# Edge loads between the first stores, a padded message table, and other places for three roots and six chunks in a two-layer graph kernel

## What was changed

The queue issued all edge loads (`src`, `dst`, types, weights) ahead of the first message store, and the weight loads in four parts behind the stores of tiles 0 to 3. Now `src` and `dst` are loaded behind the stores of tile 0, types and weights behind those of tile 1, and the other weights behind tiles 2 to 5. The message table has 3,200 rows for each type instead of 3,125, so the last tile's two stores have 128 rows instead of 53. The last output store is split into 48 and 5 rows. Three roots are placed after the gathers of chunks 2, 6 and 10 instead of 0, 4 and 7, and the one-hots and products of the first eight chunks stand at other places between the steps of the last two node tiles.

```diff
-    ZROW = 2 * NODES
+    REL_ROWS = NT * P
+    ZROW = 2 * REL_ROWS
...
-            for n, a in enumerate((src, dst, edge_type_2, edge_weight)):
-                e, c = (e_int[:, n], None) if n < 3 else (e_w, None)
+            def load_edges(n, a):
+                e = e_int[:, n] if n < 3 else e_w
...
-            def store_messages(t, rows):
+            def store_messages(t):
                 for r in range(2):
                     sp.wait_ge(s_yrow, t * 2 + (r + 1))
-                    sp.dma_start(msg_table[bass.ds(t * P + r * NODES, rows), :],
-                                 yrow[0:rows, r, :]).then_inc(s_ystored[r], 16)
-            for t in range(4):
-                store_messages(t, P)
-                for to, of in loads[t::4]:
-                    sp.dma_start(to, of).then_inc(s_wts, 16)
-            with sp.Fori(4, NT - 1) as t:
-                store_messages(t, P)
-            store_messages(NT - 1, LAST)
+                    sp.dma_start(msg_table[bass.ds(t * P + r * REL_ROWS, P), :], yrow[:, r, :]).then_inc(s_ystored[r], 16)
+            for t in range(6):
+                store_messages(t)
+                if t < 2:
+                    load_edges(2 * t, edges[2 * t])
+                    load_edges(2 * t + 1, edges[2 * t + 1])
+                else:
+                    for to, of in loads[t - 2::4]:
+                        sp.dma_start(to, of).then_inc(s_wts, 16)
+            with sp.Fori(6, NT) as t:
+                store_messages(t)
...
-            sp.dma_start(out[(NT - 1) * P:NODES, :], f_o[0][0:LAST, 0, :]).then_inc(l_stored[0], 16)
+            even = LAST // 16 * 16
+            sp.dma_start(out[(NT - 1) * P:(NT - 1) * P + even, :], f_o[0][0:even, 0, :]).then_inc(l_stored[0], 16)
+            sp.dma_start(out[(NT - 1) * P + even:NODES, :], f_o[0][even:LAST, 0, :]).then_inc(l_stored[0], 16)
...
-                    for after, w in ((0, NT - 3), (4, NT - 2), (7, NT - 1)):
+                    for after, w in ((2, NT - 3), (6, NT - 2), (10, NT - 1)):
                         if c == after:
                             root(w)
...
@@ VectorE
                 chunk_one_hot(0)
+                chunk_one_hot(1)
                 finish_scale(w - 1)
                 cell_c(w)
                 cell_h(w)
                 own_part(w - 1)
-                chunk_one_hot(1)
-                residual(w)
                 chunk_one_hot(2)
-                w = NT - 1
-                cell_c(w)
-                cell_h(w)
-                finish_scale(w - 1)
-                own_part(w - 1)
                 chunk_one_hot(3)
                 residual(w)
                 chunk_one_hot(4)
+                w = NT - 1
+                cell_c(w)
+                finish_scale(w - 1)
+                cell_h(w)
+                own_part(w - 1)
+                chunk_one_hot(5)
+                chunk_one_hot(6)
+                residual(w)
+                chunk_one_hot(7)
                 finish_scale(w)
                 own_part(w)
-                chunk_one_hot(5)
                 pairs(0, 0)
                 pairs(0, 1)
@@ TensorE
                 gates(w)
+                chunk(0)
+                chunk(1)
                 turn1(w - 1)
-                chunk(0)
                 mlp1(w)
+                chunk(2)
                 g_product(w - 1)
                 mlp2(w)
-                chunk(1)
                 mlp3(w)
                 w = NT - 1
                 gates(w)
-                chunk(2)
+                chunk(3)
+                chunk(4)
                 turn1(w - 1)
                 mlp1(w)
                 g_product(w - 1)
                 mlp2(w)
-                chunk(3)
+                own_rows(1)
+                chunk(5)
                 mlp3(w)
-                chunk(4)
-                own_rows(1)
+                chunk(6)
                 turn1(w)
-                chunk(5)
+                chunk(7)
                 g_product(w)
...
-                chunk(6)
                 for h in range(2):
                     build(0, h)
-                chunk(7)
                 chunk(8)
```

More of the change, by code:

```diff
@@ L70, in sem @@
             return ctx.enter_context(nc.semaphore(name))
-        msg_table = nc.dram_tensor("msg_table", [2 * NODES + 1, D], F32).ap()
+        msg_table = nc.dram_tensor("msg_table", [2 * REL_ROWS + 1, D], F32).ap()
         g_table = nc.dram_tensor("g_table", [NT * P, D], F32).ap()
@@ L430, in _ @@
             assert len(loads) == N_WTS
+            edges = (src, dst, edge_type_2, edge_weight)
             sp.dma_start(msg_table[ZROW:ZROW + 1, :], zeros[0:1, :]).then_inc(s_zrow, 16)
-            def store_messages(t, rows):
+            def store_messages(t):
                 for r in range(2):
                     sp.wait_ge(s_yrow, t * 2 + (r + 1))
-                    sp.dma_start(msg_table[bass.ds(t * P + r * NODES, rows), :],
-                                 yrow[0:rows, r, :]).then_inc(s_ystored[r], 16)
-            for t in range(4):
-                store_messages(t, P)
-                for to, of in loads[t::4]:
-                    sp.dma_start(to, of).then_inc(s_wts, 16)
-            with sp.Fori(4, NT - 1) as t:
-                store_messages(t, P)
-            store_messages(NT - 1, LAST)
+                    sp.dma_start(msg_table[bass.ds(t * P + r * REL_ROWS, P), :], yrow[:, r, :]).then_inc(s_ystored[r], 16)
[9 more added lines that the diff above has]
+                store_messages(t)
             def store_g(w):
@@ L479, in _ @@
             sp.wait_ge(l_out, NPT)
-            sp.dma_start(out[(NT - 1) * P:NODES, :], f_o[0][0:LAST, 0, :]).then_inc(l_stored[0], 16)
-            sp.wait_ge(l_stored[0], 16 * (NPT // 2 + 1))
+            even = LAST // 16 * 16
+            sp.dma_start(out[(NT - 1) * P:(NT - 1) * P + even, :], f_o[0][0:even, 0, :]).then_inc(l_stored[0], 16)
+            sp.dma_start(out[(NT - 1) * P + even:NODES, :], f_o[0][even:LAST, 0, :]).then_inc(l_stored[0], 16)
+            sp.wait_ge(l_stored[0], 16 * (NPT // 2 + 2))
             sp.wait_ge(l_stored[1], 16 * (NPT // 2))
@@ L996, in edge_columns @@
                     step(dve.tensor_scalar(isr[:, r, :], typT[:, :], float(r), None, ALU.is_equal))
-                    step(dve.scalar_tensor_tensor(out=isr[:, r, :], in0=srcT[:, :], scalar=float(r * NODES - ZROW),
+                    step(dve.scalar_tensor_tensor(out=isr[:, r, :], in0=srcT[:, :], scalar=float(r * REL_ROWS - ZROW),
                                                   in1=isr[:, r, :], op0=ALU.add, op1=ALU.mult))
@@ L1416, in _ @@
                 dve.wait_ge(s_nbias, NT)
-                for c in range(6, NCHUNK):
+                for c in range(8, NCHUNK):
                     chunk_one_hot(c)
```

## The computation

```python
h = relu(layernorm(x))                                   # per node row
msg[e] = relu(relu(h[src[e]] @ W[r].T + b[r]) @ W[r].T + b[r])   # r = edge_type_2[e], two types
agg = segment_sum(msg, dst, 3125)
i, f, g, o = split(agg @ W_ih.T + b_ih + b_hh, 4)
c = sigmoid(i) * tanh(g); hn = sigmoid(o) * tanh(c)
x = x + (relu(relu(hn @ W1.T + b1) @ W2.T + b2) @ W3.T + b3)
h = relu(layernorm(x))
aggr = segment_sum(edge_weight[:, None] * h[src], dst, 3125) + (1 + eps) * h
h = relu(relu(aggr @ G_W1 + G_b1) @ G_W2 + G_b2)
out = x + (h - mean(h)) * scale * rsqrt(var(h) + 1e-10) + offset
```

## Where the time went without the edit

| | |
|---|---|
| time, median of 3 (lowest, highest) | 1125.03 us (1124.18, 1125.65) |
| the profiled execution: its time, its span | 1125.38 us, 1123.6 us |
| busy: TensorE, VectorE, ScalarE, GpSimd | 967.6, 628.5, 235.8, 781.8 us |
| chain that ended last, by engine | GpSimd 53%, TensorE 20%, issue 18% |
| gathers of the first layer | 416, first starts at 136.5 us, last at 677.2 us |
| GpSimd's waits for the three moved roots' inputs | 12.0 us in 3 waits, the longest 6.6 us |
| the queue's wait for the last output store | 3.7 us |

### Its profile

One profiled execution on the slowest core, in us unless ns is written; L12 is line 12 of the kernel. 1 busy time (PEld: TensorE's weight loads), 2 busy tenths in 40 slices (PEclk: granted clock), 3 DMA queues, 4 the chain that ended last, 5 costly groups with the idle time before them and its releaser, 6 DMA issues.

```text
span 1123.6 us, 19463 instructions
## 1 busy us (share of the span) xinstructions
PE 967.6 (86%) x6859; PEld 888.9 (79%) x6859; DVE 628.5 (56%) x1873; ACT 235.8 (21%) x703; POOL 781.8 (70%) x932
## 2 busy tenths in 40 slices
PE   5999689898998998898999897789887787888886
PEld 4988567797998888898898786689777677777785
DVE  2476423856556655466576235577546656556643
ACT  3655400021221222222122121212101111111111
POOL 4424177677777777777777775676777777777774
PEclk9999855698988988999998897899889999888999
DMA  6311133233333333333333332343333333333332
GB/s 201 115 57 57 51 104 106 87 108 106 112 109 104 113 107 105 114 108 105 112 109 107 111 107 75 97 134 94 110 112 111 110 105 114 112 112 109 111 104 76
DMA packets 61471, 118.03 MB, mean 105 GB/s; under 512 B 13715, under 2 KB 37762, under 8 KB 61378
## 3 DMA queue, kind: packets, MB, share of 16 engines
q0 software_dynamic: 35232, 96.25, 29.1%
q1 hardware_dynamic: 25954, 20.28, 5.8%
q10 hardware_dynamic: 192, 0.27, 0.1%
HBM read 103.88 MB, written 12.88 MB: 104 GB/s over the span
## 4 chain that ended last, share of the span: by engine, by line
POOL 53%; PE 20%; issue 18%; DVE 3%; DMA 3%; SPq 2%; ACT 1%; ACTq 0%; DVEq 0%; POOLq 0%
POOL msgs L622 31%; POOL msgs L639 21%; PE bank L1635 4%; PE bank L1526 3%; PE bank L1518 3%; PE bank L1772 3%; POOL rstd L601 1%; PE bank L1793 1%; PE bank L1655 1%; POOL rstd L608 1%; DMA msg_table<-yrow 1%; PE bank L1708 1%; DMA msgs<-msg_table,gidx 1%; PE bank L1707 1%; PE bank L1783 1%
## 5 line engine op out<-in xcount | busy, mean ns | idle before, releaser
L622 POOL DMA_INDIRECT msgs<-msg_table,gidx x416 | 400.4, 962 | 145.9 <-issue 123.4
L639 POOL DMA_INDIRECT msgs<-g_table,got_i x318 | 307.7, 968 | 97.9 <-issue 92.9
L1635 PE MATMUL bank<-oh,msgs 128*128 128x80 f32 x1664 | 240.8, 307 | 36.9 <-DMA msgs<-msg_table,gidx 36.7
L1635 PEld LDWEIGHTS bank<-oh,msgs 128*128 128x128 f32 x1664 | 231.2, 222 | 46.1 <-DMA msgs<-msg_table,gidx 32.2
L1772 PE MATMUL bank<-oh,msgs 128*128 128x128 f32 x1272 | 176.5, 290 | 63.5 <-DMA msgs<-g_table,got_i 54.2
L1772 PEld LDWEIGHTS bank<-oh,msgs 128*128 128x128 f32 x1272 | 160.7, 201 | 78.2 <-issue 52.8
L1314 DVE TENSOR_SCALAR oh<-bank,got_s,got_w 128x128 f32<-128x128 f32 x318 | 109.2, 402 | 82.2 <-PE bank L1772 82.0
L1159 DVE TENSOR_TENSOR aggT<-aggT,bank 128x160 f32 x52 | 16.6, 319 | 152.8 <-PE bank L1635 152.7
L1308 DVE TENSOR_SCALAR shared<-bank,near_dst 128x128 f32<-128x128 f32 x175 | 60.1, 344 | 61.4 <-PE bank L1783 60.7
L1793 PE MATMUL bank<-e_mem,shared 128*128 128x128 f32 x700 | 88.6, 288 | 3.0 <-DMA shared<-g_table 3.0
L1655 PEld LDWEIGHTS bank<-aggT,ihT 128*128 128x128 f32 x600 | 83.4, 221 | 8.1 <-DVE aggT L1159 5.7
(11 more groups left out here) (278 smaller groups left out, 1209.0 us busy)
## 6 DMA issues: line engine op xcount, KB each, us to landing
msgs<-msg_table,gidx POOLq DMA_INDIRECT x416, 2.7
msg_table<-yrow SPq DMA_DIRECT2D x48, 128.0 KB
msgs<-g_table,got_i POOLq DMA_INDIRECT x318, 2.7
g_table<-aggT SPq DMA_DIRECT2D x25, 128.0 KB
out_dram<-ih_raw SPq DMA_DIRECT2D x12, 256.0 KB, 2.7
xr<-in_x_dram SPq DMA_DIRECT2D x1, 1792.0 KB
xr<-in_x_dram SPq DMA_DIRECT2D x1, 896.0 KB, 5.3
shared<-g_table SPq DMA_DIRECT2D x7, 128.0 KB, 2.3
```

What stands on the lines that cost most here:

```text
L622: pool.indirect_dma_start(msgs[:, b, j, :], None, msg_table, bass.IndirectOffsetOnAxis(ap=gidx[:, t:t + 1], axis=0)).then_inc(s_gathered[b ...
L639: pool.indirect_dma_start(slot_msg[:, 3 * (c % 6) + n, :], None, table, bass.IndirectOffsetOnAxis(ap=got_i[:, t:t + 1], axis=0)).then_inc( ...
L1635: last = pe.matmul(bank[b][:, k * P:k * P + width], msgs[:, b, j, k * P:(k + 1) * P], oh[:, b, j, 0:width], start=(j == 0), stop=(j == GRO ...
```

## Measured

The edit saved 0.92% of the run time.

The changed kernel takes 1114.5 us (median of four runs), the kernel before 1125.3 us beside it: ratio 0.9908, 95% interval 0.9888 to 0.9928. The forecast was 1113 us in a range of 1105 to 1120. The span of the profiled execution falls from 1123.6 to 1113.1 us, by 10.5 us.

A forecast was written before the change was run, and what follows sets the result against it. Three stretches were taken to set the end, with GpSimd's gathers setting the pace between them and passing on any shift. 4 + 2.3 + 4.5 + 1 = 11.8 us took 1125.0 to about 1113 us, range 1105 to 1120.

The forecast's parts named there:

- Edge loads behind the first stores: Head: tile 0's store goes out when its rows are ready; 4 us, most of TensorE's 4.88 us idle time.
- The 128-row last store: End of the table stage: the padded store behaves like a whole tile, 3.15 us against 5.47; 2.3 us go.
- The last node tiles: Last node tiles' chain: chunk 0's 2.42 us moves into a gap, the 2.24 us one-hot wait goes; 4.5 us.
- The split output store: End of the kernel: splitting the last store saves up to 1 us of the 3.7 us wait.

## Looking back

### Why the prediction's sum was near, and which of its terms were wrong

The main cause of the 10.8 us is the front of the kernel. There the first layer's gathers start 8.3 us sooner (128.16 us instead of 136.48), 4.7 us because tile 0's messages are stored ahead of the edge loads and 3.6 us because the last store has 128 rows instead of 53; the gathers run at GpSimd's own pace after that, and the last of the 416 is still 8.2 us ahead. The end's split store adds 1.6 us. The reordered last node tiles, forecast as 4.5 us, gave 0.9 us in the profile and less than the times can show. That the sum came near was in part luck: this term was far too large, and the three others were too small.

- **Edge loads behind the first stores: forecast 4 us, measured 4.7.** The mechanism was right. With the edge loads ahead of the stores in the queue, ScalarE waited 6.50 us for tile 0's store; with the stores first, this wait was gone. Putting only the edge loads back cost 4.8 us at the end (1119.3 us against 1114.5) and 5.6 us at the products that count edges in the table stage. The prediction held that part of the stall would stay, because of the load of x and because tile 1's store would stand behind eight edge loads. Nothing of it stayed: their issues took 0.25 to 0.43 us each there, where the first one had taken 2.44 us behind the large load of x (in the changed kernel the store of the zero row, issued in that place, took 2.48 us). The later edges did cost something: GpSimd waited 3.18 us for them and TensorE 0.65 us behind it.
- **The 128-row last store: forecast 2.3 us, measured 3.6 in the profile.** The mechanism was right and the size was off. The forecast took the first store of the kernel, 3.15 us, as what a whole-tile store costs; that one went out behind all of the edge loads, and the last store takes only 1.70 us. With this part alone in the kernel before, the time fell to 0.9960 of it (0.9946 to 0.9973), 4.5 us. Splitting the 53 rows into 48 and 5 did nearly the same without padding, 0.9968 (0.9955 to 0.9981). Taking the padding out of the changed kernel brought the first gather 3.55 us later again, but its times, between 1113.0 and 1117.7 us, do not tell what reached the end. The 53-row store had kept the DMA engines busy for 0.07 of their time, about one of 16. The Trainium skill, "DMA: Bandwidth & Descriptors", section "Why a DMA increments its semaphore by 16 and not by 1", says that a transfer is shared out over the largest number of engines, up to 16, that divides the outermost sizes of both sides; 53 is a prime and gets one, 48 and 128 get 16. The trace agrees, with 1.1 engines at work for 53 rows.
- **The last node tiles: forecast 4.5 us, measured 0.9 in the profile. This step failed.** The prediction took it that what the chain of the last node tiles gains, GpSimd gains too, and that 2.42 us of a chunk's products and a wait of 2.24 us for a one-hot simply leave that chain. From the last of the 416 gathers to the last tile's third network product the chain did gain 5.0 us (35.56 instead of 40.51). From there to the tile's turn (the transposing of its normalized rows, which needs its root), where the one-hot's wait had been, it took 5.80 us instead of 5.22: the root now came late, as the next point tells. From the turn to the first window products (the products with the `l_window` tiles) it took 17.67 us instead of 16.71, with the granted clock at 0.50 for 6 us of it. Before these TensorE, done early with the moved chunks, had no work for 3.94 us while the windows were loaded, its granted clock fell, and the window products took 5.88 us instead of 3.36. So 5.0 less 0.6, 1.0 and 2.5 left 0.9 us at the gather behind the window products. GpSimd's buffers come free only behind these products, so the waits it no longer has at the roots (12.0 us in all) came back as waits for buffers, 16.0 us instead of 5.0, one of them 9.52 us long. With the old order put back the kernel took 1114.2 us, no more than with the new one. With 28 extra products that nobody reads in TensorE's wait, the window products took 3.36 us and the kernel 1111.3 us; its profile is 3.9 us shorter than the changed kernel's, of which 1.8 lie ahead of the last of the 416 gathers, where the two do the same, and 1.9 between it and the gather behind the window products.
- **A root that now comes late.** The third root was placed behind the gathers of chunk 10. Its input was ready at 706.82 us, and GpSimd came to it at 708.86, so 2.04 us of the 3.77 us for which TensorE then waited are this delay. TensorE ran behind that wait at a granted clock of 0.50, its lower level of 1.2 GHz, from 710 to 716 us. The chain that ended last runs through this root and on to the window products. The prediction asked only where GpSimd waits for a root, not who waits for GpSimd. What this alone costs at the end was not tried.
- **The split output store: forecast up to 1 us, measured 1.6.** From the last root to the end of the span 5.73 us became 4.15, and the queue's last wait fell from 3.7 to 1.1 us. In all five profiles with the split this stretch took 4.0 to 4.7 us, in all three without it 5.7 to 5.8. The cause is taken to be that of the message store; no run changed this store alone.

The profile's 10.5 us are thus 4.7 + 3.6 + 0.9 + 1.6, less 0.1 lost in the gathers and 0.2 between the last node tiles and the end, where the forecast had 11.8. What stays open is the exact worth of the new node order. From the last of the 416 gathers to the gather behind the window products, the three executions that have the new order without the extra products took 67.8 to 68.5 us, the four with the old order 69.3 to 70.0, so about 1.4 us on average. The times show no difference.

### What to carry to other kernels

Look for a last store with a row count such as 53, which no number from 2 to 16 divides: here this short tail took three times as long as a whole tile (5.47 us against 1.70), and padding and a split each cured it. In one queue, put the issue that something waits for ahead of bulk loads that nobody needs yet. When a reorder removes waits, look for the next thing that frees the buffers, and for who waits for the steps that were moved back: here the gain ran into a late root and into the load of the windows, and the pause during that load slowed TensorE for the work that everybody was waiting for.

### What the runs showed of the hardware that had not been expected

- A pause of TensorE of 3.94 us cost another 2.5 us behind it: the granted clock of the next stretch was 0.56, and products of 3.36 us took 5.88. In the kernel before a pause of 2.96 us at the same place was followed by a clock of 1.00. The longest pause was not the dearest: with the edge loads put back ahead of the stores TensorE paused there for 5.54 us, the clock behind it was 0.67, and the same products took 4.94 us. The Trainium skill, "TensorE: Matmul & The Clock Gate", section "What's actually happening", says that the clock's gate goes by how busy the engine has recently been, between 1.2 and 2.4 GHz; the run with extra products in the pause agrees, with 1.00 in that stretch.
- The stage of the 416 gathers, with the same instructions, is not equally long in every execution. From the first to the start of the last it took 540.86 us in the changed kernel and 539.77 with the old order of the node tiles, which differs only behind that stage, so profiles of single executions tell parts of 1 us apart only stretch by stretch.
